# The 8-expert gate with tile rows stationary, and constants converted in another stage

**Trace summary.** How to read it: one execution, slowest core, us unless ns; L and a number is a source line. 1 busy time by engine, 2 the same in 40 slices (tenths; PEclk the granted TensorE clock), 3 DMA queues, 4 the chain that set the end, 5 groups by cost and what they waited for, 6 DMA issues and landing times.

```text
span 653.9 us, 14851 instructions
## 1 busy us (share of the span) xinstructions
PE 469.6 (72%) x4998; PEld 377.5 (58%) x4998; DVE 414.0 (63%) x1217; ACT 352.4 (54%) x755; POOL 333.6 (51%) x339
## 2 busy tenths in 40 slices
PE   4999621114696670068999999883599999999934
PEld 1345510014584550045787778732499999989934
DVE  4386778889632112279999999899534444544456
ACT  1578656610122130028777777531288988988823
POOL 3000000002777877275888888520566777777750
PEclk9899655555698776557999999795599999999977
DMA  7011459500266543620000000054511111111129
GB/s 261 3 34 35 98 133 297 233 0 1 66 169 164 105 94 32 160 113 2 3 3 4 2 3 3 24 136 90 174 46 43 54 53 51 55 54 52 51 87 340
DMA packets 40329, 54.40 MB, mean 83 GB/s; under 512 B 10240, under 2 KB 30784, under 8 KB 39872
## 3 DMA queue, kind: packets, MB, share of 16 engines
q1 hardware_dynamic: 29584, 40.11, 19.4%
q0 software_dynamic: 10240, 13.12, 9.4%
q10 hardware_dynamic: 432, 0.23, 0.1%
HBM read 34.01 MB, written 19.43 MB: 82 GB/s over the span
## 4 chain that ended last, share of the span: by engine, by line
PE 34%; POOL 20%; DVE 16%; issue 12%; DMA 9%; ACT 8%; SPq 0%; POOLq 0%; DVEq 0%; ACTq 0%
POOL arena L586 7%; PE psum L1863 6%; PE psum L1869 6%; PE psum L1879 6%; PE psum L1555 5%; PE psum L1527 5%; DMA y_odd<-arena,idx_w 3%; ACT arena_b L1358 3%; POOL v_x L576 3%; POOL x_tok L569 2%; ACT arena_b L1356 2%; POOL x_tok L593 2%; POOL results L617 2%; POOL scratch L532 2%; POOL y_even L542 1%
## 5 line engine op out<-in xcount | busy, mean ns | idle before, releaser
L532 POOL DMA_INDIRECT scratch<-table,idx x32 | 34.6, 1082 | 162.5 <-DVE idx L890 153.3
L608 POOL DMA_INDIRECT arena<-normed,gather_i x64 | 62.0, 969 | 45.5 <-DVE gather_i L1189 22.5
L1235 DVE SCALAR_TENSOR_TENSOR extra<-scratch,owned,extra 128x128 f32 x71 | 25.1, 354 | 79.4 <-ACT scratch L1492 36.9
L617 POOL DMA_INDIRECT results<-extra,dest_i x64 | 63.0, 985 | 21.4 <-issue 10.1
L586 POOL TENSOR_TENSOR arena<-arena,peak 128x1024 f32<-128x1024 f32 x32 | 60.9, 1902 | 24.9 <-DVE peak L1039 24.9
L1468 ACT COPY arena_b<-w_sb 128x768 f32 x71 | 58.5, 824 | 19.2 <-issue 19.2
L1378 ACT ACTIVATE arena_b<-psum,bu_sb 128x512 f32<-128x512 f32 (+1 forms) x24 | 16.5, 686 | 94.1 <-PE psum L1675 94.1
L1527 PE MATMUL psum<-cst,arena 128*128 128x128 f32 x320 | 53.5, 283 | 11.8 <-DMA arena<-normed,gather_i 9.8
L1863 PE MATMUL psum<-scratch,arena_b 128*128 x426 | 61.5, 281 | 0.4 <-issue 0.4
L1869 PE MATMUL psum<-scratch,arena_b 128*128 x426 | 60.4, 279 | 0.0
L1879 PE MATMUL psum<-arena 128*128 128x128 f32 x426 | 58.9, 275 | 0.0
(11 more groups left out here) (267 smaller groups left out, 1190.7 us busy)
## 6 DMA issues: line engine op xcount, KB each, us to landing
arena<-in_w_down_dram SPq DMA_DIRECT2D x8, 768.0 KB, 4.6
w_sb<-in_w_dram SPq DMA_DIRECT2D x3, 1536.0 KB, 10.7
table<-extra SPq DMA_DIRECT2D x8, 256.0 KB, 2.3
y_even<-x_tok SPq DMA_DIRECT2D x16, 128.0 KB
y_odd<-zeros SPq DMA_DIRECT2D x4, 512.0 KB
normed<-extra SPq DMA_DIRECT2D x8, 256.0 KB, 2.3
x_image<-x_tok SPq DMA_DIRECT2D x16, 128.0 KB
x_tok<-x_image SPq DMA_DIRECT2D x1, 2048.0 KB, 8.4
```

Source lines behind the costliest of these rows:

```text
L532: nc.gpsimd.indirect_dma_start(out=rows_b[:, e // 4 % 4, e % 4, :], out_offset=None, in_=table[:, :], in_offset=bass.IndirectOffsetOnAxis( ...
L608: nc.gpsimd.indirect_dma_start(out=rows_d[:, t % ROWS_D, :], out_offset=None, in_=normed[:, :], in_offset=bass.IndirectOffsetOnAxis(ap=gat ...
L617: nc.gpsimd.indirect_dma_start(out=results[:, :], out_offset=bass.IndirectOffsetOnAxis(ap=dest_i[:, t:t + 1], axis=0), in_=y_ring[:, t % R ...
```

**Starting point.**

| | before |
|---|---|
| median of 3 runs | 655.15 us (653.28 to 656.09) |
| profiled execution, its own time | 655.71 us |
| its span in the trace | 653.9 us |
| TensorE busy | 469.6 us (72%) |
| VectorE busy | 414.0 us (63%) |
| ScalarE busy | 352.4 us (54%) |
| GpSimd busy | 333.6 us (51%) |
| chain that ended last, by engine | PE 34%, POOL 20%, DVE 16%, issue 12%, DMA 9%, ACT 8% |

**Task.**

```python
xf = x.reshape(-1, D)                       # 4096 x 128, layer-normed
gate_logits = xf @ gate_w.T                 # 4096 x 8
weights, indices = jax.lax.top_k(gate_logits, 2)
weights = jax.nn.softmax(weights, axis=-1)
combine = jnp.zeros((N, E)).at[jnp.arange(N)[:, None], indices].add(weights)
for e in range(E):
    h = jax.nn.silu(xf @ w1[e].T) * (xf @ w3[e].T)
    out = out + combine[:, e:e + 1] * (h @ w2[e].T)
```

**Modification.** For each tile the 128 transposed rows become the stationary operand and the 8 gate columns move, so that the logits come out with tokens on the partitions, 16 tiles side by side in a PSUM bank. The choices read that bank. The copy of the bank, the transposes back and the copies to `lg` are gone. The gate's weights are no longer padded. The constants are converted at the end of the 32-expert stage, ahead of the attention.

```diff
+            nc.vector.tensor_scalar(before_b[:], C("tri"), -1.0, None, ALU.add)
+            nc.vector.tensor_copy(lane_h, C("lane").unsqueeze(2).to_broadcast([P, P, COLS_D]))
+            nc.vector.tensor_copy(tile_no_h, C("tile_no")[:, 0:SLOTS_D].unsqueeze(2).to_broadcast([P, SLOTS_D, COLS_D]))
+            nc.vector.tensor_copy(token_h[:].rearrange("p r c -> p (r c)"), C("token_code"))
+            nc.vector.memset(ones_b[:], 1.0)
+
             nc.vector.tensor_scalar(qb_scaled[:], qkb[:, 0:1], SCALE, None, ALU.mult).then_inc(c_rel, 1)
...
+            def logits(h):
+                return psum[:, (2, 5)[h], 0:16 * EXPERTS_D].rearrange("p (t e) -> p t e", e=EXPERTS_D)
...
             def top_two(h):
                 tiles = slice(16 * h, 16 * h + 16)
-                best(h, lg[:], peak1, first)
-                link(nc.vector.scalar_tensor_tensor(lg[:, tiles, :], first[:, tiles, :], -3.0e38, lg[:, tiles, :],
+                dve.wait_ge(d_log, BLOCKS // 2 * (h + 1))
+                best(h, logits(h), peak1, first)
+                link(nc.vector.scalar_tensor_tensor(lg[:, tiles, :], first[:, tiles, :], -3.0e38, logits(h),
                                                     ALU.mult, ALU.add))
-                best(h, lg[:], peak2, second)
-
-            gate_rows(0)
-            nc.vector.tensor_scalar(before_b[:], C("tri"), -1.0, None, ALU.add)
-            nc.vector.tensor_copy(lane_h, C("lane").unsqueeze(2).to_broadcast([P, P, COLS_D]))
-            nc.vector.tensor_copy(tile_no_h, C("tile_no")[:, 0:SLOTS_D].unsqueeze(2).to_broadcast([P, SLOTS_D, COLS_D]))
-            nc.vector.tensor_copy(token_h[:].rearrange("p r c -> p (r c)"), C("token_code"))
-            nc.vector.memset(ones_b[:], 1.0)
-            link(gate_logits(0))
+                best(h, lg[:, tiles, :], peak2, second)
+
             top_two(0)
-            gate_rows(1)
-            link(gate_logits(1))
             top_two(1)
...
-                    rows = slice(GATE_ROWS * (m % 4), GATE_ROWS * (m % 4 + 1))
-                    nc.tensor.matmul(psum[rows, (2, 5)[m // 4], :], gw[:], xt[:, m % 2, :], start=True,
-                                     stop=True).then_inc(d_log, 1)
-
-            def gate_back(h):
-
-                pe.wait_ge(d_rows, h + 1)
-                for k in range(4):
-                    ins = transpose(psum[:, 6 + h, P * k:P * (k + 1)], xn[:, h, k, :])
-                ins.then_inc(d_log, 1)
+                    for k in range(4):
+                        at = EXPERTS_D * (4 * (m % 4) + k)
+                        ins = nc.tensor.matmul(psum[:, (2, 5)[m // 4], at:at + EXPERTS_D], xt[:, m % 2, P * k:P * (k + 1)],
+                                               gw[:], start=True, stop=True)
+                    ins.then_inc(d_log, 1)
...
             for n in range(2, BLOCKS + 1):
                 gate_block(n)
-                if n == BLOCKS - 3:
-                    gate_back(0)
-            gate_back(1)
```

More of the change, by code:

```diff
@@ L41 @@
 EXPERTS_D, FF_D = 8, 384
-GATE_ROWS = 32
 CHUNKS_D = FF_D // P
@@ L248, in metaformer @@
         att = sb("att", [P, 2, P])
-        gw = sb("gw", [P, GATE_ROWS])
+        gw = sb("gw", [P, EXPERTS_D])
         w13_sb = sb("w13_sb", [P, EXPERTS_D, 2, FF_D])
@@ L411, in metaformer @@
         c_st = sem("c_st")
-        d_rows = sem("d_rows")
         f_scaled = sem("f_scaled")
@@ L1112, in best @@
                 rank_h = rank8[:, tiles, :]
-                link(nc.vector.tensor_reduce(top_of[:, tiles], of[:, tiles, :], AX.X, ALU.max))
-                link(nc.vector.tensor_tensor(hit[:, tiles, :], of[:, tiles, :], wide(top_of[:])[:, tiles, :], ALU.is_equal))
+                link(nc.vector.tensor_reduce(top_of[:, tiles], of, AX.X, ALU.max))
+                link(nc.vector.tensor_tensor(hit[:, tiles, :], of, wide(top_of[:])[:, tiles, :], ALU.is_equal))
                 link(nc.vector.tensor_tensor(hit[:, tiles, :], hit[:, tiles, :], rank_h, ALU.mult))
@@ L1931, in lay_out @@
     gate_w = a["L1_ffn_gate_w"]
-    gate_pad = np.zeros((P, GATE_ROWS), gate_w.dtype)
-    gate_pad[:, :EXPERTS_D] = gate_w.T
     v_cols = np.arange(P).reshape(HEADS // 2, 2, HDIM).transpose(1, 0, 2).ravel()
@@ L1950, in lay_out @@
         "mask": window_mask(),
-        "gate_w": gate_pad,
+        "gate_w": gate_w.T,
         "w1": a["L1_ffn_w1"].transpose(2, 0, 1),
```

**Forecast.** VectorE was taken to set the gate's end, then TensorE's last logit near 437.0 us; second choices would end at 440.6, 4.2 us earlier, shifting all that follows. Expected 651.2 us, 649.6 to 653.9 with 8 in 10.

**Outcome.** About level: a run takes 0.45% more time than it did.

Over 16 runs of each, the changed kernel took 657.09 us (median, 654.55 to 661.70) against 654.19 us before (650.56 to 658.52). The ratio is 1.0045, with a 95% interval from 1.0024 to 1.0065: slower by just under half a per cent. The span in the trace is 654.9 us against 653.9 us.

A forecast was written before the change was run, and what follows sets the result against it.

The forecast's parts named there:

- VectorE's own work at the end of the gate shrinks to two halves of choices: Gate stage: of 11.75 us after the last normalization only the choices remain, so VectorE alone could finish 7.1 us after it.
- Eight passes with a load of 128 rows by 128 cost about 0.84 us a block, so the last logit comes near 437.0 us: Gate matmuls on TensorE: about 0.84 us a block against 1.04 for two wide matmuls; last logit near 437.0, before 438.43.
- The strongest way to slower: Gate: eight-column matmuls leave TensorE's clock low; blocks about 2.8 us, last logit near 445, end about 659 us; slower 0.08.
- All that follows hangs on the choices and shifts whole, less a little where the gathers meet the reload of `x_tok`: After the gate: slots, inversion, gathers and expert tiles shift with second choices, 4.2 us earlier, less a little at the reload.
- The constants cost at most 1 us: 32-expert stage: some 2.1 us of constants land in VectorE's 17.04 us idle; counted as nothing, at most 1 us through GpSimd's scatters.

**Why the prediction was wrong.**

The forecast was 651.2 us, 4 us below the time before; measured was 2.9 us above it in 16 runs of each (657.09 against 654.19 us, ratio 1.0045), and in a second set of runs 1.06 us above it (656.57 against 655.51 us, ratio 1.0025).

- **VectorE's own work at the end of the gate shrinks to two halves of choices.** That was right, though after the change it was TensorE that VectorE waited for, 1.46 and 5.60 us. The second half of choices took 3.57 us (444.45 to 448.02) where 3.55 was forecast, and with the gate's columns padded to 128 the logits' difference came 7.19 us after the last normalization, where 7.1 was forecast for VectorE alone.
- **Eight passes with a load of 128 rows by 128 cost about 0.84 us a block, so the last logit comes near 437.0 us.** This is the step that failed, and the main cause of the measured outcome: the gain did not come because the gate ran at TensorE's lower clock. The price was read off loads at the higher one. With eight columns TensorE's granted clock stayed at the lower level, 1.2 GHz, through all eight gate blocks, in each of the four traces of kernels with this gate; eight loads took 1.83 us, a block with its transposes 2.46, and the last logits were ready at 444.4 us, 10.5 us after the last normalization where 3.9 was forecast. With the columns padded to 128 and nothing else altered, the clock rose to 2.4 GHz with the second block, the block took 1.33 us, and the kernel took 652.55 us: 0.5% below the kernel before (ratio 0.9950, interval 0.9924 to 0.9977) in place of 0.25 to 0.45% above. At that level eight loads took 0.97 us, little more than the 0.84 forecast. The mean granted clock over the span says the same of the timed runs: its median is 0.806 to 0.808 for the kernels with eight columns, and 0.817 to 0.819 for the kernel before and for those with 128 or 512 columns.
- **The strongest way to slower named this clock, with blocks of 2.8 us, a last logit near 445 and an end at 659 us.** The mechanism was there, at a chance of 0.08 for slower, and it is what happened in the gate. The logit came within 1 us of that partly by luck: a block took 2.46 us and not 2.8, but the last normalization ended 0.8 us later than in the kernel before. The end rose by 2.9 and 1.06 us, less than the 4 us named, and the first expert tile did not move with the logit, for the next reason.
- **All that follows hangs on the choices and shifts whole, less a little where the gathers meet the reload of `x_tok`.** This failed too: the reload did not take a little off the shift but nearly all of it. In the kernel before the gathers of the first rows went out 1.9 us behind a 2 MB reload of `x_tok` and took 6.26 us; after the change they went out 4.2 us behind it and took 3.79 us. The first expert tile started 37.5 us after the last normalization before and 37.4 us after, although the choices came 2.4 us later on the same scale. In all five traces in which the gathers go out behind the reload the tile starts 37.2 to 37.5 us after the last normalization, whether the choices end 10.9 or 14.2 us after it. With the reload held back until the first rows were in, the kernel before started that tile at 35.4 us and the full change at 37.2 us, and their times were 653.49 and 657.33 us. Up to the first expert tile a gate that is longer by 2.4 us is thus nearly free in this kernel (with the old place of the constants it took 0.9994 of the time before, 0.9965 to 1.0024), and one that is shorter gains only when its gathers get ahead of the reload, as with 128 columns. There, counted from the last normalization, the choices ended 4.6 us sooner than before and the first two tiles started 6.8 and 5.1 us sooner, and the time fell by 3.0 us (652.55 against 655.53 us).
- **The constants cost at most 1 us.** About right: moved alone they gave a ratio of 1.0003, though the interval (0.9977 to 1.0029) is too wide to show 1 us. What they cost is on GpSimd: after the change two scatters beside the conversions took 2.16 and 1.63 us instead of 1.54 (a third of 2.06 us has its like in the kernel before, with 2.23), and from the last scaling of expert rows to the first sum it took 21.0 to 21.8 us in five traces with the constants there and 20.5 to 20.9 us in three without, about 0.5 us on the mean; in the trace with the constants alone it was 1.08 us more than before. The Trainium skill, page "SBUF — State Buffer", section "SBUF: two separate sides", says that VectorE in its two-port modes and GpSimd lock each other out of a shared port pair; the longer scatters agree with that, and so does the large conversion, 1.53 us there against 1.21 us in the gate; with 128 columns it took 1.22 us there, and the scatter beside it 2.51. No run here shows the port itself, or the mode in which the conversions ran.

That the padded gate turns the loss into a gain shows that the lower clock is why the forecast gain was missing. Why the full change is above the kernel before by 0.25 to 0.45%, and not by the 0.1% or so (an estimate) that the traces account for (0.5 us at the scatters, nothing at the first expert tile), stays open: the gate alone gave 0.9994 and the constants alone 1.0003, each with an interval of about 0.3% to either side, so no run separates a further cause from the scatter of the times.

**What to carry to other kernels.**

A price per pass holds only at the clock at which it was read. Where a change makes TensorE's moving side narrow, look at the granted clock ahead of the stage, cost the stage at both levels, and try padding the moving side: here 128 columns in place of 8 cost 0.2 us a block at the lower level and gave back 1.1 us once the clock was up. And before an earlier result is counted as time saved, look for a large transfer that runs beside what waits for the result: here choices that came up to 3 us later left the first expert tile within 0.4 us of where it was.

**What the runs showed of the hardware that was not expected.**

- TensorE's busy share does not tell its clock: in three stretches of 4 us in the changed gate it was busy for all 4.00 us at a granted clock of 0.50, and with sixteen times the columns over the same loads it was at 1.00, again at 4.00.
- Eight passes of 128 columns took 1.92 us at the lower clock, where eight passes of 8 columns took 1.72: the load of the stationary tile sets most of the price.
- A gather whose rows come within 3.7 us with no large load ahead took 6.88 and 6.26 us when it went out 0.24 and 1.9 us behind a 2 MB load; 4.2 us behind one, with that load still landing, it took 3.79. Why the distance matters, no run shows.
